# A fused attention and expert block: later issue of the large SP transfers, the routing over four groups, the scatter from group 5 and the experts ahead of group 14

## The diff under test

Four things are changed, all of them places in the program or in time; no instruction is added or left out.

- The zeroing of `xs_sorted` moves from ahead of group 0 to chunk 4 of group 1, which is behind the guard of group 2.
- The weights of expert e move from group e to group e + 3, at chunk 4 as before.
- `load_stack(b + 1, 1)` moves from chunk 1 to chunk 4 of the first group of sequence b, which is behind the guard of the next group (chunk 3).
- The routing's later routines move: the sums from (2, 3) to (2, 9), the tiles from (2, 5) to (3, 1), the ranks from (2, 9) to (3, 3), the slots from (3, 1) to (3, 9), the experts from (3, 5) to (4, 1), the gate from (3, 9) to (4, 3), written as (group, chunk). The scatter runs in groups 5 to 12 and not in 4 to 11. The experts come ahead of group 14, and with them all that counts from `FFN_AT`: the gathers, the gating, the additions, and the store of sequence 5's output, which goes from chunk 11 of group 25 to chunk 8 of group 26, since its projection is now added first.

```diff
-FFN_AT = 12
+FFN_AT = 14
...
-SCATTER_FROM, SCATTER_AT = 4, (1, 4, 5, 8)
+SCATTER_FROM, SCATTER_AT = 5, (1, 4, 5, 8)
...
-            sp.wait_ge(zero_made, 1)
-            sp.dma_start(xs_dram.rearrange("(k p r) c -> p k (r c)", r=FR, p=P),
-                         xst[:].rearrange("p r c -> p (r c)").unsqueeze(1).broadcast_to([P, NST // FR, FR * C])
-                         ).then_inc(zero_stored, 16)
+
+            def store_zeroes():
+                sp.wait_ge(zero_made, 1)
+                sp.dma_start(xs_dram.rearrange("(k p r) c -> p k (r c)", r=FR, p=P),
+                             xst[:].rearrange("p r c -> p (r c)").unsqueeze(1).broadcast_to([P, NST // FR, FR * C])
+                             ).then_inc(zero_stored, 16)
...
                 if c == (8 if n == 0 else 3) and n + 1 < GROUPS:
                     load_guard(n + 1)
-                if c == 4 and n < E:
-                    load_weights(n)
+                if (n, c) == (1, 4):
+                    store_zeroes()
+                if c == 4 and 3 <= n < 3 + E:
+                    load_weights(n - 3)
...
-                if (g, c) == (0, 1) and 0 < b and b + 1 < NB:
+                if (g, c) == (0, 4) and 0 < b and b + 1 < NB:
                     load_stack(b + 1, 1)
...
             routing = {(1, 2): route_first, (1, 4): route_onehot, (1, 11): route_counts, (2, 1): route_second,
-                       (2, 3): route_sums, (2, 5): route_tiles, (2, 9): route_ranks, (3, 1): route_slots,
-                       (3, 5): route_experts, (3, 9): route_gate}
+                       (2, 9): route_sums, (3, 1): route_tiles, (3, 3): route_ranks, (3, 9): route_slots,
+                       (4, 1): route_experts, (4, 3): route_gate}
```

## The program it belongs to

```
xn     = layernorm(x)                                    # x: (8, 512, 128)
q,k,v  = split(xn @ w_attn + b_attn)                     # 16 heads of width 8
s      = q k^T / sqrt(8) + slope[head] * position(key)   # ALiBi, then the causal mask
attn   = (softmax(s) @ v) @ w_proj + b_proj
logits = xn @ wr + br                                    # 8 experts
gate   = top_p0 / (top_p0 + top_p1);  e = argmax(logits) # one expert per token
ffn    = gate * (gelu(xn @ w1[e] + b1[e]) @ w2[e] + b2[e])   # inner width 512
out    = x + attn + ffn
```

## Baseline

| what | value |
|---|---|
| runs | 450.55, 454.4, 459.12 us (median 454.4) |
| profiled execution, its own time | 452.06 us |
| its span, first to last instruction | 450.4 us |
| mean granted TensorE clock | 0.918 of full speed |
| PE / DVE / ACT / POOL busy | 87% / 67% / 63% / 54% of the span |
| moved by DMA | 48.13 MB, 107 GB/s on the mean |

### Its profile

How to read it: one execution, slowest core, us unless ns; L and a number is a source line. 1 busy time by engine, 2 the same in 40 slices (tenths; PEclk the granted TensorE clock), 3 DMA queues, 4 the chain that set the end, 5 groups by cost and what they waited for, 6 DMA issues and landing times.

```text
span 450.4 us, 11127 instructions
## 1 busy us (share of the span) xinstructions
PE 393.3 (87%) x3866; PEld 224.0 (50%) x3866; DVE 302.1 (67%) x495; ACT 285.0 (63%) x703; POOL 241.9 (54%) x369
## 2 busy tenths in 40 slices
PE   5856798889989993999999899989997997999974
PEld 3433333334434442999999744434443443444422
DVE  6796689986856784455555486877885884678501
ACT  4753346666846761866666777667775774667771
POOL 4441224478776884222222378795885984466321
PEclk8865859999987997999999999999999997899997
DMA  8897823385263225122222303272283163100000
GB/s 177 243 279 158 292 53 125 116 200 173 87 210 102 96 71 135 55 65 69 70 70 90 87 20 107 90 178 90 62 197 114 39 165 78 37 20 3 25 1 25
DMA packets 45980, 48.13 MB, mean 107 GB/s; under 512 B 6497, under 2 KB 40194, under 8 KB 45938
## 3 DMA queue, kind: packets, MB, share of 16 engines
q1 hardware_dynamic: 42064, 40.40, 33.2%
q0 software_dynamic: 3296, 6.76, 4.9%
q10 hardware_dynamic: 578, 0.40, 0.3%
HBM read 25.39 MB, written 21.89 MB: 105 GB/s over the span
## 4 chain that ended last, share of the span: by engine, by line
PE 60%; DMA 10%; DVE 10%; ACT 6%; POOL 5%; SPq 4%; issue 4%; ACTq 0%
PE ps L1193 14%; PE ps L1167 13%; PE ps L1125 8%; PE ps L1133 8%; DMA stack<-guard_p 6%; DVE mx L749 4%; PE ps L1051 4%; ACT probs L589 3%; PE ps L1016 2%; PE ps L1253 2%; POOL xs_sorted L948 2%; PE ps L1044 2%; SPq L380 2%; POOL probs L938 2%; SPq L390 1%
## 5 line engine op out<-in xcount | busy, mean ns | idle before, releaser
L589 ACT ACTIVATE probs<-ps 128x512 f32<-128x512 f32 (+2 forms) x384 | 190.9, 526 | 107.5 <-PE ps L1193 103.6
L749 DVE TENSOR_REDUCE mx<-ps 128x2 f32<-128x1024 f32 (+2 forms) x192 | 196.5, 1045 | 71.8 <-PE ps L1051 70.0
L1193 PE MATMUL ps<-stack 61*128 61x256 bf16 (+3 forms) x512 | 130.6, 314 | 21.5 <-ACT probs L589 10.6
L938 POOL TENSOR_SCALAR_AFFINE_SELECT probs<-probs 128x512 f32<-128x512 f32 x128 | 82.3, 647 | 95.1 <-ACT probs L589 93.3
L1044 PE MATMUL ps<-stack 59*128 59x256 bf16 (+3 forms) x512 | 103.4, 321 | 7.5 <-DMA stack<-qk_parts 3.8
L1167 PE MATMUL ps<-probs,vt 128*18 128x512 f32 (+3 forms) x1024 | 99.1, 461 | 3.2 <-POOL probs L938 3.2
L1193 PEld LDWEIGHTS ps<-stack 61*128 61x128 bf16 x512 | 38.4, 94 | 117.9 <-ACT probs L589 68.6
L1051 PE MATMUL ps<-tri,swap_b 64*128 64x64 bf16 (+1 forms) x384 | 72.8, 206 | 0.0
L1051 PE MATMUL ps<-tri,cbf 64*128 64x64 bf16 (+1 forms) x384 | 64.8, 205 | 0.0
L920 POOL DMA_DIRECT2D ys_sorted<-yst x39 | 21.1, 540 | 61.3 <-DVE yst L796 60.9
L566 ACT ACTIVATE hid<-ps,wcur 128x128 f32<-128x128 f32 x156 | 44.8, 375 | 0.5 <-PE ps L1125 0.5
(11 more groups left out here) (129 smaller groups left out, 387.2 us busy)
## 6 DMA issues: line engine op xcount, KB each, us to landing
stack<-qk_parts SPq DMA_DIRECT2D x64, 192.0 KB, 5.2
qk_parts<-qkp SPq DMA_DIRECT2D x16, 384.0 KB, 3.2
qk_parts<-qkp SPq DMA_DIRECT2D x16, 256.0 KB, 3.4
wall<-L_ffn_w SPq DMA_DIRECT2D x16, 256.0 KB
xs_sorted<-xst SPq DMA_DIRECT2D x1, 2496.0 KB, 12.1
xst<-xs_sorted SPq DMA_DIRECT2D x39, 64.0 KB, 1.8
ys_sorted<-yst POOLq DMA_DIRECT2D x39, 64.0 KB, 2.1
xt<-L_attn_x SPq DMA_DIRECT2D x8, 256.0 KB, 6.6
```

Source lines behind the costliest of these rows:

```text
L589: act.activation(p[:, e, slots[0]:slots[0] + ns], ps[:, ST_BANK[c % 2], 0:ns * w].rearrange("p (s w) -> p s w", s=ns), ACT.Exp).then_inc(e ...
L749: dve.tensor_reduce(mx[:, n % 2, :, slots[0]:slots[0] + k, tb], src, AX_X, ALU.max, negate=True).then_inc(mx_done, 1)
L938: pool.affine_select(out=p, in_=p, compare_op=ALU.is_ge, fill=0.0, base=0, pattern=[[0, G], [1, P]], channel_multiplier=-1).then_inc(p_mas ...
L1193: last = pe.matmul(ps[:, ST_BANK[c % 2], i * w:(i + 1) * w], stack[at:at + N_STACK, b % 2, 1, 2 * g + s, P * sb_:P * (sb_ + 1)], stack[at: ...
```

## Expected

PE, busy 87% of the span, was taken as the bound, so time returns where it idles or runs at its lower clock. 6.15 + 3.8 + 4.0 + 7.4 = 21.4 us off 452.06 gave 431, range 424 to 442.

## Timing with the edit

Change in run time: -3.8%.

| | median | runs | ratio to the kernel before |
|---|---|---|---|
| before | 452.75 us | 4, 450.55 to 459.12 | |
| changed | 433.94 us | 4, 432.12 to 438.58 | 0.9616 (0.9499 to 0.9732) |
| changed, on another chip | 434.39 us | 6, 431.16 to 436.6 | 0.9671 (0.9607 to 0.9736) |

The changed kernel is faster by 3.3 to 3.8%. A ratio compares only the executions of each kernel within 1.5% of its fastest, a median takes in all, and the kernel before has more of the long ones: the gain is 15 to 17 us by the ratios and 19 by the medians. Forecast were 431 us in a range of 424 to 442. The profiled execution took 435.5 us, with a span of 433.9 where it was 450.4.

What follows compares the result with a forecast made beforehand.

Steps and rivals of the forecast that it cites:

- The guards: Groups 17, 21 and 25: with four transfers moved behind the guard, PE's whole stall ahead of them goes, 6.15 us.
- Group 25's clock: Group 25: without the stall before it, it takes group 29's time, 9.42 and not 13.19 us, giving 3.8 us.
- The front: Groups 1 to 5: guard waits of 1.72 and 1.32 us go, plus 1.0 from groups 1 to 4; 4.0 us (bounds 0 and 7.5).
- the zeroing out of the way brings 1.72 us: Ahead of group 1: without the zeroing before it, the guard lands before PE wants it, so 1.72 us come back.
- The 1.0 us taken for groups 1 to 4: Groups 1 to 4, bound by DVE: of at most 4.45 us to gain there, 1 was taken.
- The experts' start: After the scatter: a group in between ends PE's 5.71 us wait for the first tile; first `tile_down` 7.4 us sooner.
- the copy of the first weights: Experts' start: PE then waits only for DVE's first copy, till 172.15, so `tile_up` starts 5.57 us sooner.
- the rival that had a chance of 0.21: Group 8 keeps the high clock too, giving back 3.8 us more, for 427 us; chance 0.21.
- a sign by which the prediction called itself wrong: The prediction is wrong if, among other signs, the low clock moves to other groups in place of 25.
- The guards are not late behind four transfers: Answers a rival: guards still late behind the first four transfers, so 6.15 + 3.8 come back, 441 us; chance 0.14.
- That the falls of the clock have another cause than the stalls: Rival: the stalls do not cause the falls, group 25 falls anyway and 3.8 us stay, 435 us; chance 0.08.
- The slower rival: Groups 2 to 12: PE's waits for DVE and POOL hold the clock down, 3.8 us more per group; chance 0.05.

Runs made afterwards that it cites:

- the run with six: Changed kernel with two of the four transfers of `load_stack(b + 1, 1)` back at chunk 1, so six go ahead of the guard: 435.66 us, ratio 0.9642.
- `stack` undone: Changed kernel with `load_stack(b + 1, 1)` back at chunk 1: 447.41 us, ratio 0.9957.
- the front undone: Changed kernel with the zeroing back ahead of group 0 and the weights back in groups 0 to 7: 436.54 us, ratio 0.9658.
- `stack` and experts alone: Kernel before with `load_stack(b + 1, 1)` at chunk 4, scatter from group 5 and experts ahead of group 14, nothing else: 435.77 us, ratio 0.9632.
- `stack` alone: Kernel before with only `load_stack(b + 1, 1)` moved from chunk 1 to chunk 4: 442.05 us, ratio 0.9833.

## Looking back

### Why the prediction was right

**The sum.** The four terms forecast came to 6.3 + 3.8 + 3.0 + 6.3 = 19.4 us of the 21.4. A fifth gain (4.3) and losses of 7.0, which the forecast put at nothing, came on top: 16.7 by this count, for a span that fell by 16.5.

**The guards: right, in size too.** Groups 16, 20 and 24 lost 10.51 - 8.75, 10.94 - 8.74 and 10.65 - 8.29, together 6.3 us, for a forecast of 6.15. The step from eight transfers to four, at 1.03 us each, was borne out by the run with six. The Trainium skill (DMA: Bandwidth & Descriptors, Specifications) was set against it with a ceiling of 435 GB/s, by which, as an estimate, group 25 would have kept a wait of 0.5 us; it kept none, and 0.44 with six transfers ahead, so the rows' slower rate was the one to reckon with.

**Group 25's clock: right.** 13.19 - 9.41 = 3.8 us, as forecast, and again in the run with this part alone. In the kernel before the clock fell in the last half microsecond of the stall, and not right after it (1.00 from 374.78 to 376.5, 0.50 from 376.6 to 377.08). In the two traces in which PE waits 2.3 us or more ahead of this group the clock falls (13.19 us, and 10.85 with `stack` undone); in the other twelve, with no wait or 0.44 us, the group takes 9.41 or 9.42.

**The front: nearly right in size, but not by the moved zeroing.** Groups 0 to 4 went from 63.25 us (38.48 to 101.73) to 60.30, 3.0 us for a forecast of 4.0. Of these, 1.32 are the wait ahead of group 5, which the moved half of `stack` takes away by itself. The step that failed is that the zeroing out of the way brings 1.72 us. With the zeroing at its old place PE waits for group 1's guard 1.72 us in the kernel before and 1.28 with the front undone, but 0.21 with `stack` and experts alone, and not at all with `stack` alone, where the stretch takes 60.15 us. PE was through group 0 after 14.9 and 15.2 us in the first two, and after 15.6 and 15.7 in the other two; the granted clock was 0.69 and 0.64 there against 0.59. So it waits where it comes sooner. And with the front undone, where the wait is 1.28 us, the stretch takes 61.02, against 60.1 to 60.9 in seven traces (the changed kernel's two, and five of its variants with the zeroing moved and the routing spread): less than 1 us of the wait is lost. The prediction named DVE as the bound of this stretch and then still counted a wait of PE at its beginning in full. The 1.0 us taken for groups 1 to 4 did not come from the routing, which takes 1.1 us more where it is spread.

**The experts' start: right in mechanism, 1 us too much.** 11.02 - 4.68 = 6.3 us for 7.4. The term that was too large is the copy of the first weights: it was put at 0.94 us behind the last `weigh`, as in group 11, but group 13 ends with a projection, whose addition goes first on DVE (0.68 us, L855), and `tile_up` starts 1.41 us behind. ACT also copies the second tile before it loads its table, as it did before, and so begins the load 0.42 us after that `tile_up` has ended (188.25 to 188.67); most of the rest lies there. That PE waited for the scatters alone was too simple: about 2 of the 5.71 us went with the transfers of `stack` beside them.

**The clock that was left out.** Group 8 gave back 13.51 - 9.19 = 4.3 us: the rival that had a chance of 0.21. Nothing in the change was seen to bring it, so the forecast left it out, and no run shows that the change did. The wait itself is as it was: PE's 1.41 to 1.42 us for POOL's mask at the end of group 7 stand in thirteen of the fourteen traces, and the clock fell around their end in five. Four of the five are all the kernels with the zeroing and the weights at their old places (the kernel before, `stack` alone, `stack` and experts alone, the front undone); the fifth is `stack` undone, which has them at the new ones, as have the eight without a fall. Its wait, and its groups 7 and 8:

```profile
131.53 1.48 PE L1171 MATMUL ps<-probs,vt 128*18 128x384 f32 x8 [1.41 <-POOL probs L942]
```
```profile
122.30:132.95 10.65, 8.80 (x101) 4.04 (x98) 7.49 (x12) 5.89 (x13) 9.64 (x14) 0.93 0.47 156
132.95:142.99 10.04, 9.69 (x102) 4.16 (x99) 7.25 (x9) 7.03 (x15) 7.27 (x12) 0.90 0.88 218
```

So the old places are not needed for the fall. Whether they make it likelier, or the moment at which PE comes to the wait does, was not tried. On the other side, the clock fell in group 14, after PE's wait of 1.11 us for the exponential's table. The same wait in group 12 of the kernel before had no fall behind it. Group 14 took 11.63 us in the changed kernel, and in its second trace, without a fall, 10.16:

```profile
261.44:271.60 10.16, 8.93 (x98) 4.16 (x99) 6.89 (x8) 8.28 (x16) 5.17 (x10) 1.00 0.10 28
```

That is, in part, a sign by which the prediction called itself wrong: the low clock in other groups in place of 25. It also fell earlier in the last group, 19.68 us where it was 17.76, and the first group began 2.6 us later (41.10 against 38.48; in the second trace 38.73). In sum: -6.3 -3.8 -3.0 -6.3 -4.3, and +2.6 (start), +0.5 (group 5, 9.96 us, now the first that scatters), +2.0 (groups 12 to 14 with the experts' restart), +1.9 (end): -16.7, against 450.4 - 433.9 = 16.5 of span. The falls that the forecast left out nearly cancel, 4.3 us gone against 1.5 (group 14) and 1.9 (the end) come, which is luck in a single trace.

**The rivals.** The guards are not late behind four transfers. That the falls of the clock have another cause than the stalls was put by the rule of the Trainium skill (TensorE: Matmul & The Clock Gate, Why this matters for your kernels), which ties drops to longer idle stretches than these. The traces disagree: falls stand behind waits of 1.11 and 1.41 us, though only in some of them. So short waits of PE are followed by a fall in some executions and not in others; whether they cause it, and what decides between them, stays open here. The slower rival did not come: groups 2 to 7 of the changed kernel keep the full clock but for the end of the fall in group 1 and 2.

### What to carry to other kernels

In a queue that works in order, a small transfer on the critical path belongs ahead of the bulk, and how much bulk may go ahead of it can be reckoned from the landings: count the transfers, take the interval between two landings, and compare with the time until it is wanted. A stage that waits for scattered data wants other work between the last scatter and itself. Where another engine bounds a stretch, a wait of PE at its start can be worth much less than it shows: here less than 1 us of 1.28. And a wait seen in one trace may be missing in the next, with nothing changed about it.

### What was not expected

- Clock falls of TensorE behind waits of PE of only 1.11 and 1.41 us, in some traces and not in others, group 14's in one of two of the same kernel; one costs from about 1 us (groups 7 and 8 together with `stack` alone, 20.17, against 19.22 in the changed kernel) to 4.3 us (group 8).
- A scatter whose data the tiles' loads could have about 2 us later where transfers of `stack` were issued beside it.
- Spreading DVE's routing over one group more lengthened groups 0 to 4 from 59.17 to 60.30 us.
